# Eight-image tiles of one parity, 128+64 feature blocks and one value store a stage in a small transformer block

## The edit

The change retiles the tokens and rearranges what depends on it.

- A tile of 128 tokens now holds 16 patch positions of eight images of one parity. The features are contracted in a block of 128 rows and one of 64; the 64 rows of the two tiles of a stage lie in partitions 0 to 63 and 64 to 127 and are multiplied one behind the other, into different PSUM banks. The rows of ones are gone: biases are added in the copies out of PSUM, and `turn_biases` is gone.
- Queries and keys of a stage are one group in banks 0 and 1. ScalarE copies all keys (eight copies a stage); VectorE copies values and logits, and `spread_keys` is gone.
- The values of a stage are stored by one DMA instead of four. The first inputs come from SyncE's and ScalarE's queues.
- ScalarE clears `vd`; GpSimd does the tree path of the first six tiles and adds the output bias. The last stage is projected tile by tile into banks of its own, the output is stored tile by tile, and the idle matmuls at the start are shorter (128 columns), with others after the last projection.
- The order of the stages on each engine and the bank plan are new.

The core of the diff, cut at lines with "..." and without eight leading spaces; removed functions can be seen in the kernel above. Of the order of the calls on TensorE the new one is shown.

```diff
-FIRST = ((0, 1), (1, 3), (3, KC))
+FIRST = ((0, 1), (1, 2), (2, 4), (4, KC))
...
+qkB = ps[:, 0:2]
+valB = ps[:, 3:5, 0:E]
...
+    def store_values(s):
+        sp.wait_ge(v_copied, s + 1)
+        sp.dma_start(v_scratch[s], v_sb[:, s % 2].rearrange("p c t w -> p (c t w)")).then_inc(v_stored[s], 16)
+    def load_values(s):
+        sp.wait_ge(v_stored[s], 16)
+        if s < 2:
+            sp.wait_ge(vd_zero, s + 1)
+        else:
+            sp.wait_ge(pe_att, 2 * (s - 1))
+        for n in range(HC):
+            src = v_scratch[s].rearrange("(n b) (g w) -> n (b g) w", b=HB16, w=C)[:, :, n * HD:(n + 1) * HD]
+            sp.dma_start(vd[NT * n + 1:NT * (n + 1), s % 2, :, n * HD:(n + 1) * HD], src).then_inc(v_back[s], 16)
...
+    load_first(0)
+    load_first(2)
...
+    store_cls_values()
+    store_values(0)
+    spread_cls_values()
+    load_values(0)
+    store_values(1)
+    store_values(2)
+    load_values(1)
+    store_values(3)
+    load_values(2)
+    load_values(3)
...
+    def path_of(g):
+        pool.wait_ge(h2_added, (2, 3)[g])
+        tree_path(pool, after, g).then_inc(path_ready, 1)
...
+    def clear_values(i):
+        sc.wait_ge(idle_set, 1)
+        sc.activation(vd[:, i, :, 0:C], idle[0:KR, 0:C].unsqueeze(1).to_broadcast([KR, 2 * SB, C]), ACT.Copy).then_inc(vd_zero, 1)
...
+    def copy_keys(s):
+        sc.wait_ge(pe_qk, s + 1)
+        for n in range(QH):
+            sc.activation(patch_places(kda[:, s, n]), by_image(KA_AT, 0, P), ACT.Identity, scale=mask4[:, n:n + 1], bias=kbias[:, 0, n:n + 1])
+        for n in range(QH):
+            sc.activation(patch_places(kdb[:, s, n]), by_image(QB_AT, 64, P), ACT.Identity, scale=mask[0:64, n:n + 1], bias=kbias[0:64, 1, n:n + 1])
...
+    load_first(1)
+    load_first(3)
+    sc.dma_start(hx[0:B, TILES, 0:D], cls_tok.to_broadcast([B, D])).then_inc(in_cls, 16)
+    sc.dma_start(pos[:, 0], posb[0:P:2, 0:2].rearrange("p h d -> h p d")).then_inc(in_pos, 16)
+    sc.dma_start(pos[:, 1], posb[:, 2]).then_inc(in_pos, 16)
+    clear_values(0)
+    clear_values(1)
...
+    def copy_values(s):
+        dve.wait_ge(pe_v, s + 1)
+        if s >= 2:
+            dve.wait_ge(v_stored[s - 2], 16)
+        dve.tensor_tensor(v_sb[:, s % 2], valB[:, :, 0:D].rearrange("p t (c w) -> p c t w", c=2),
+                          bvob[:, 0:D].rearrange("p (c w) -> p c w", c=2).unsqueeze(2).to_broadcast([P, 2, 2, C]), ALU.add).then_inc(v_copied, 1)
...
+    def last_residual(i):
+        t = TILES - 2 + i
+        dve.wait_ge(pe_o, ST + i)
+        dve.wait_ge(hb_added, ST + 1)
+        dve.tensor_tensor(h2x[:, t], lastB[i], hx[:, t], ALU.add).then_inc(h2_added, 1)
...
     def values(s):
         pe.wait_ge(hT_copied, s + 1)
+        if s == 0:
+            pe.wait_ge(woT_copied, 1)
+        else:
+            pe.wait_ge(lg_ready, s)
+        if s == 1:
+            pe.wait_ge(h_added, ST)
         for t in range(2):
-            for c in range(2):
-                last = pe.matmul(valB[:, t], hnT[0:C + c, c, tokens(s) + t * P:tokens(s) + (t + 1) * P], wvx[0:C + c, c], start=(c == 0), stop=(c == 1))
+            pe.matmul(valB[:, t], hnT[:, s, t, 0:P], wq[:, 0, 2 * D:], start=True, stop=False)
+        for t in range(2):
+            R = slice(64 * t, 64 * t + 64)
+            last = pe.matmul(valB[:, t], hnT[R, s, 2, 0:P], wq[R, 1, 2 * D:], start=False, stop=True)
         last.then_inc(pe_v, 1)
...
+    def queries_keys(s):
         pe.wait_ge(hT_copied, s + 1)
         if s == 0:
-            pe.wait_ge(in_wqk, 16)
-            pe.wait_ge(bias_copied, 1)
-            pe.wait_ge(woT_copied, 1)
+            pe.wait_ge(in_wqkv, 64)
+            pe.wait_ge(hcT_copied, 1)
+            pe.wait_ge(h_added, 2)
         else:
-            pe.wait_ge(q_copied, s)
-        n = TOK if s else TOK + 1
-        for dst, col in ((qbB, 2), (qaB[s], 0)):
-            for c in range(2):
-                last = pe.matmul(dst[:, 0:n], wqk[0:C + c, c, col * P:(col + 1) * P],
-                                 hnT[0:C + c, c, tokens(s):tokens(s) + n], start=(c == 0), stop=(c == 1))
-        last.then_inc(pe_q, 1)
-    def keys(s):
-        pe.wait_ge(hT_copied, s + 1)
-        if s:
-            pe.wait_ge(kda_ready, s)
+            pe.wait_ge(qk_copied, s)
+        for col, at in ((0, QA_AT), (1, KA_AT), (2, QB_AT)):
+            w = slice(col * P, (col + 1) * P)
+            n = [P, P if s else P + 1]
+            for t in range(2):
+                pe.matmul(qkB[:, t, at:at + n[t]], wq[:, 0, w], hnT[:, s, t, 0:n[t]], start=True, stop=False)
+            for t in range(2):
+                R = slice(64 * t, 64 * t + 64)
+                last = pe.matmul(qkB[:, t, at:at + n[t]], wq[R, 1, w], hnT[R, s, 2, 0:n[t]], start=False, stop=True)
+        last.then_inc(pe_qk, 1)
...
+    def out_main(dst, s, t):
+        pe.matmul(dst, oT[:, 0, s, t].rearrange("p n b -> p (n b)"), wo[:, 0], start=True, stop=False)
+    def out_rest(dst, s, t):
+        R = slice(64 * t, 64 * t + 64)
+        return pe.matmul(dst, oT[R, 1, s, t].rearrange("p n b -> p (n b)"), wo[R, 1], start=False, stop=True)
...
+        out_main(outB[:, 0], s, 0)
+        out_main(outB[:, 1], s, 1)
+        out_rest(outB[:, 0], s, 0)
+        out_rest(outB[:, 1], s, 1).then_inc(pe_o, 1)
...
     pe.wait_ge(idle_set, 1)
+    idle_matmuls(firstB)
+    project_first()
     turn_cls()
     project_patches(1)
+    turn_hn(0)
     turn_wout()
     mean_win()
+    queries_keys(0)
+    project_patches(2)
+    turn_hn(1)
+    values(0)
     cls_values()
+    queries_keys(1)
     scores(0)
+    turn_hn(2)
     project_patches(3)
+    queries_keys(2)
+    fold_wout()
+    values(1)
+    scores(1)
+    turn_hn(3)
+    values(2)
     turn_probs(0, 0)
+    queries_keys(3)
+    values(3)
+    scores(2)
     turn_probs(0, 1)
+    turn_probs(1, 0)
     attend(0, 0)
+    attend(0, 1)
+    scores(3)
     turn_outputs(0, 0)
+    turn_probs(1, 1)
+    attend(1, 0)
     turn_outputs(0, 1)
+    turn_probs(2, 0)
+    attend(1, 1)
+    turn_outputs(1, 0)
     project_out(0)
+    turn_probs(2, 1)
     turn_outputs(1, 1)
     attend(2, 0)
     turn_probs(3, 0)
     attend(2, 1)
+    project_out(1)
+    turn_outputs(2, 0)
     turn_probs(3, 1)
     attend(3, 0)
     turn_outputs(2, 1)
     attend(3, 1)
     turn_outputs(3, 0)
     project_out(2)
     turn_outputs(3, 1)
+    project_last(0)
     project_cls()
+    project_last(1)
+    idle_matmuls([tailB] * 3)
     turn_coef(0)
     tree_out(0)
+    idle_matmuls([tailB] * 5)
     turn_coef(1)
     tree_out(1)
     turn_coef(2)
```

More of the change, by code:

```diff
@@ L33 @@
 TF = 32
-WARM = 2
-CONSTS = 12
+CONSTS = 3
+HB16 = SB // 2
+QW = P + 1
+KA_AT, QA_AT, QB_AT = QW, 0, 2 * QW
 def vit_block(nc, first_in, x_in, posb, w_qkv, w_out_in, bvo, cls_tok, w_node, small_in, out_patch, out_cls):
@@ L70, in vit_block @@
         mask4 = sb("mask4", [P, QH])
+        kbias = sb("kbias", [P, 2, QH])
+        qbias = sb("qbias", [P, 4])
         headof = sb("headof", [KR, HC])
         mhalf = sb("mhalf", [P, 3])
-        meanw = sb("meanw", [C, C])
-        idle = sb("idle", [P, 512])
+        meanw = sb("meanw", [P, P])
+        idle = sb("idle", [P, P])
         hx = sb("hx", [P, ALLT, E])
@@ L126, in vit_block @@
-        scB = ps[:, 5:8, 0:SB * NT]
[L127 to L133, removed]
+        embedB = [ps[:, 4:6, 0:D]] + [ps[:, b, 0:2 * D].rearrange("p (t d) -> p t d", t=2) for b in (1, 6, 3)]
+        firstB = [ps[:, 6, 0:P], ps[:, 6, 0:P], ps[:, 4, D:D + P], ps[:, 0, 2 * P:3 * P], ps[:, 0, 3 * P:4 * P]]
@@ new lines, in vit_block @@
+        tailB = ps[:, 0, 0:P]
+        clsTB, trB = ps[:, 0], ps[:, 2]
+        qkB = ps[:, 0:2]
+        valB = ps[:, 3:5, 0:E]
+        scB = ps[:, 5:8, 0:SB * NT]
+        meanB, woTB, w2B, vclsB = ps[:, 6], ps[:, 3:5, 0:D + P], ps[:, 5], ps[:, 2]
+        pTB = [ps[:, 2], ps[:, 3]]
+        attB = [ps[:, b, 0:4 * VW].rearrange("p (g w) -> p g w", w=VW) for b in (4, 3)]
+        oTB = [ps[:, 0], ps[:, 1]]
+        outB = ps[:, 5:7, 0:E]
+        lastB = [ps[:, 7, 0:E], ps[:, 2, 0:E]]
+        clsoB = [ps[:, 3, 0:E], ps[:, 4, 0:E]]
@@ L176, in patch_places, with by_image, tree_path, down @@
         def patch_places(ap):
-            return ap.rearrange("p (b n) -> p b n", n=NT)[:, :, 1:]
-        def by_image(ap):
-            return ap.rearrange("p (n b) -> p b n", b=SB)
+            return ap.rearrange("p (t b n) -> p t b n", t=2, n=NT)[:, :, :, 1:]
+        def by_image(at, lo, hi):
+            return qkB[lo:hi, :, at:at + P].rearrange("p t (n b) -> p t b n", b=HB16)
         TREES = ((0, 4), (4, 2), (6, 3))
+        def tree_path(eng, after, g):
+            t0, nt = TREES[g]
+            T = slice(t0, t0 + nt)
+            src = h2x[:, T, D:D + NI]
+            eng.tensor_scalar(side[:, T, :, 0], src, 0.0, None, ALU.is_le)
+            after(eng.tensor_scalar(side[:, T, :, 1], src, 0.0, None, ALU.is_gt))
+            eng.tensor_copy(path[:, T, 1:3], side[:, T, 0])
+            def down(parents, a, n):
```

(207 more changed lines are left out.)

565 lines of the change are left out of this document (214 added, 351 removed).

## What the kernel has to compute

```python
h = patches @ W + b + pos_emb                       # 64 x 16 x 192, K = 768
h = concat([cls_tok, h], axis=1)                    # 64 x 17 x 192
qkv = layernorm(h) @ w_qkv.T + b_qkv                # 12 heads of 16
o = softmax(q * 16**-0.5 @ k.T + 1.0) @ v           # within one image
h = h + o @ w_out.T + b_out
n = layernorm(h); logits = n @ weights_in.T         # 21 nodes
# walk 10 steps down a tree from node 0: next = 2*i + 1 + (logits[i] > 0), clipped to 20
h = h + sum_over_path(gelu(logit) * weights_out[node])
```

## Where the time went without the edit

| what | before |
|---|---|
| time, median of 3 runs (range) | 93.08 us (92.29 to 94.31) |
| the profiled execution's own time | 93.42 us |
| its span | 91.5 us |
| TensorE (PE) busy | 77.6 us (85%) |
| VectorE (DVE) busy | 54.7 us (60%) |
| ScalarE (ACT) busy | 32.6 us (36%) |
| GpSimd (POOL) busy | 13.6 us (15%) |
| mean granted TensorE clock | 0.926 of full speed |
| chain of waits, by engine | PE 71%, DVE 10%, SyncE's queue 5%, DMA 5%, ACT 3% |

### Profiler output for the unedited kernel

The page is one execution under the profiler, slowest core; times in us unless marked ns, Lnnn a source line. Parts: engine busy times, 40 slices in busy tenths (PEclk is TensorE's granted clock), DMA queues, the critical chain, the costliest instruction groups (busy, mean ns, idle before and its releaser), DMA issues.

```text
span 91.5 us, 2441 instructions
## 1 busy us (share of the span) xinstructions
PE 77.6 (85%) x991; PEld 63.6 (70%) x991; DVE 54.7 (60%) x152; ACT 32.6 (36%) x89; POOL 13.6 (15%) x26
## 2 busy tenths in 40 slices
PE   3999999999999997799997999985299997961450
PEld 2486879888998995788995989764287886730210
DVE  4749995960705826368610659275966465898530
ACT  5000030416900584052565924564068444030100
POOL 2039913032000032100000002000030000303000
PEclk9999999999999999999999999999555999999555
DMA  1989999500002144003154235405210000000333
GB/s 23 323 235 370 323 258 389 204 0 18 3 6 64 31 47 42 0 0 75 22 50 65 61 33 48 87 17 54 26 11 7 0 0 0 7 0 0 124 134 107
DMA packets 17886, 7.47 MB, mean 82 GB/s; under 512 B 15730, under 2 KB 16980, under 8 KB 17876
## 3 DMA queue, kind: packets, MB, share of 16 engines
q1 hardware_dynamic: 17876, 7.32, 32.6%
HBM read 5.67 MB, written 1.65 MB: 80 GB/s over the span
## 4 chain that ended last, share of the span: by engine, by line
PE 71%; DVE 10%; SPq 5%; DMA 5%; ACT 3%; issue 2%; DVEq 0%
PE ps L651 13%; PE ps L802 8%; PE ps L632 6%; PE ps L729 6%; PE ps L715 5%; PE ps L829 5%; PE ps L647 5%; PE ps L777 5%; PE ps L764 4%; SPq L222 3%; PE ps L817 3%; PE ps L741 3%; DMA vd<-v_scratch 3%; DMA v_scratch<-v_sb 2%; DVE dif L482 2%; DVE smax L479 2%
## 5 line engine op out<-in xcount | busy, mean ns | idle before, releaser
L651 PE MATMUL ps<-first,x_sb 128*128 128x192 f32 x72 | 12.3, 327 | 0.0
L651 PEld LDWEIGHTS ps<-first,x_sb 128*128 128x128 f32 x72 | 11.8, 190 | 0.2
L802 PE MATMUL ps<-vd,pT 102*32 102x102 f32 x256 | 8.5, 282 | 1.7 <-ACT pT L335 1.0
L253 POOL TENSOR_TENSOR rstd<-ve,mhalf 128x2 f32<-128x2 f32 (+1 forms) x4 | 2.9, 735 | 43.6 <-DVE ve L421 43.6
L488 DVE RECIPROCAL rinv<-ps 128x24 f32<-128x24 f32 x8 | 2.5, 307 | 11.4 <-PE ps L802 11.4
L802 PEld LDWEIGHTS ps<-vd,pT 102*32 102x32 f32 x256 | 6.6, 124 | 3.6 <-ACT pT L335 2.5
L777 PE MATMUL ps<-small,ex 128*102 128x128 f32 x32 | 6.1, 331 | 2.3 <-DVE dif L482 2.3
L729 PE MATMUL ps<-hnT,wqk 96*128 96x256 f32 (+3 forms) x32 | 7.7, 382 | 0.0
L335 ACT ACTIVATE pT<-ps 102x512 f32<-102x512 f32 x7 | 4.2, 598 | 8.6 <-PE ps L777 8.6
L632 PE MATMUL ps<-idle 128*128 128x512 f32 x8 | 5.7, 847 | 1.5 <-DVE idle L546 1.5
L715 PE MATMUL ps<-wvx,hnT 96*128 96x213 f32 (+1 forms) x32 | 6.9, 356 | 0.0
(11 more groups left out here) (106 smaller groups left out, 133.7 us busy)
## 6 DMA issues: line engine op xcount, KB each, us to landing
x_sb<-x_in SPq DMA_DIRECT2D x3, 768.0 KB, 8.8
v_scratch<-v_sb SPq DMA_DIRECT2D x16, 48.0 KB
vd<-v_scratch SPq DMA_DIRECT2D x24, 32.0 KB, 2.7
first<-first_in SPq DMA_DIRECT2D x1, 672.0 KB, 6.3
first<-first_in SPq DMA_DIRECT2D x1, 448.0 KB, 3.5
out_patch<-fin SPq DMA_DIRECT2D x1, 384.0 KB, 2.4
out_patch<-fin SPq DMA_DIRECT2D x2, 192.0 KB, 2.0
pos<-posb SPq DMA_DIRECT2D x1, 288.0 KB, 6.1
```

The lines of the kernel that those rows point to most:

```text
L651: last = pe.matmul(embedB[s][:, t], patches[s][:, k, t * P:(t + 1) * P], wtok[:, k], start=(k == 0), stop=(k == KC - 1))
L802: last = pe.matmul(attB[i][32 * j:32 * j + 32, 2 * g + c], pT[:, i, 2 * g + c, 32 * j:32 * j + 32], vd[:, s % 2, c, 8 * i + 4 * g + j], st ...
```

## A guess before measuring

TensorE was taken to bound the kernel (busy 77.6 of 91.5 us), so the sum went by what leaves its stream: 93.1 - 5.9 - 0.8 - 2.5 - 1 + 1 gives 83.9; predicted 84.0 us, 79.5 to 88.5.

## Timing with the edit

Run time went up by 35.5%.

The changed kernel takes 126.19 us (median of four runs, 125.14 to 127.16) against 93.59 us before: 1.355 times as long, 95% interval 1.345 to 1.366. The prediction, 84 us, has the wrong sign. Executions of one kernel differ in their granted clock, so the ratio and its interval use only the faster executions, while a median is over all of them.

| stretch (us) | before | after | difference |
|---|---|---|---|
| start to the first transpose of normalised patch tokens | 17.3 | 24.6 | +7.3 |
| from there to the end of the last projection | 63.2 | 74.1 | +10.9 |
| from there to the last addition of the output | 8.3 | 8.3 | 0 |
| from there to the end (output stores) | 2.7 | 17.7 | +15.0 |
| span | 91.5 | 124.6 | +33.1 |

What follows compares the result with a forecast made beforehand.

Steps and rivals of the forecast that it cites:

- the store of the values: At the third stage's scores: values return earlier with one store instead of four, counted within a gain of 2.5 us.
- The pairs of 64-row products: Values, output projection, queries and keys on TensorE: halves run at the same time, four products cost three, 5.9 us less.
- The biases: On TensorE: turning the biases, 0.84 us, goes away; counted as 0.8 us less.
- The stall in the middle: Third stage's scores: 2.4 us idle and about 1.5 us of slow clock; other stages' work between the scores gains 2.5 us.
- ScalarE's extra copies: Four more key copies a stage, near 1.9 us, and queries and keys waiting for two banks; charged 1 us.
- The tail: End of the kernel, 0.61 clock, TensorE half idle: tree paths off VectorE and idle matmuls should give 1 us.
- The way to the slow side: Halves run in turn and TensorE waits for ScalarE's eight copies in four stages: 5.9 us lost, 2 added, about 92 us.

## Afterwards

### Why the prediction was wrong

**The main cause of the outcome is the shape of two kinds of transfer, which the prediction put at nothing without giving a reason.** The change loads half of the position table and stores all patch outputs with an outermost dimension of 2 (`"p h d -> h p d"`). The stores ran at 44 to 46 GB/s with a DMA share of 0.13 to 0.14, and two of 16 DMA engines would be 0.125. With only the position load split into two loads of 64 rows at the same addresses the kernel took 110.98 us, with only the output stores given 128 outer rows 112.10 us, with both 97.19 us. The changed kernel took 126.19 us and the kernel before 93.59, so the two shapes are 29.0 of the 32.6 us lost. The reverse holds too: the kernel before, with nothing but its output stores turned into 2 x 64 rows, took 105.25 us instead of 93.17. The rule is in the Trainium skill, page "DMA: Bandwidth & Descriptors", section "Why a DMA increments its semaphore by 16 and not by 1" (the number of engines is the largest one up to 16 that divides the slowest dimensions of both sides); these runs agree with it. Of all transfers the prediction speaks only of the store of the values, one instead of four. The position load and the output stores, whose access patterns are new too, stand in no term of its sum; that is the step that failed.

**The sum began at the wrong place.** The prediction reasoned that TensorE bounds the kernel, so that the sum goes by what leaves its stream. That was true of the kernel before, but a change can make a new bound. The position table is needed by the first addition to the embedded patches, so all the work behind that addition waited for it: its landing at 20.3 us put the first transpose of normalised tokens at 24.6 us, against 17.3 us before and 15.5 us with the load mended. The idle stretch also cost clock: the granted clock was 0.50 from 20.3 to 34 us and a group of four products for queries took 1.88 us instead of 1.06. With the load mended the stretch after it, up to the last projection, was 7.2 us shorter. And the stores lie behind all work, where nothing hides them: 17.7 us from the last addition to the end, against 2.7 us before.

**TensorE's stream did not get shorter either.** The best version (both transfers mended and ScalarE's order changed, 92.81 us, fastest execution 90.74) is still far from 84 us. In that fastest execution TensorE was busy for 73.9 us without the idle matmuls, at a mean clock of 0.977; before it was 71.9 us at 0.926. The sum had taken 6.7 us off for the pairs and the biases. What this version did gain in the middle stretch (61.1 us instead of 63.2) came from waiting and clock: TensorE was idle there for 0.7 us instead of 5.3, at full clock instead of 0.95.

**The pairs of 64-row products: mechanism right, size wrong.** The prediction read from the scores' rows that products in different row halves overlap, so that four products cost three, and counted 0.41 us for the values, 0.41 us for the output projection and 0.65 us for queries and keys a stage, 5.9 us in all. They do overlap: forced into the same half, a pair takes 0.64 instead of 0.42 us and 0.92 instead of 0.56 us. Values went from 1.65 to 1.28 us a stage, a gain of 0.37 us and near the forecast; the output projection gained 0.36 us. Queries and keys got slower, from 2.61 to 3.19 us. The failed step in this term is that it took a product's cost as proportional to its columns: the new layout cuts the 256 columns of a product into two pieces of 128, and a piece with all 128 rows takes 0.32 us, not the half of 0.435 us. A product with 128 weight columns and only 21 streamed columns takes 0.33 us as well, and one with 64 weight columns and 21 streamed ones 0.22 us, so the floor looks like that of loading weights; that it is this was not tried by itself. The overlap is also less than complete: four products cost as much as 3.3 full pieces of 128 columns (1.06 us by 0.32) or 3.6 of 213 columns (1.28 us by 0.36), not three. The net gain of the pairs over both kinds of product is 0.37 + 0.36 - 0.58 = 0.15 us a stage, 0.6 us in all, not 5.9.

**The biases.** The 0.84 us for turning the biases was not measured by itself. It lies before the first transpose, which came 1.8 us earlier than before once the load was mended (15.5 instead of 17.3 us).

**The stall in the middle.** The prediction gave back 2.5 us because other work now lies between the scores, and charged 1 us for ScalarE's extra copies. In the changed kernel TensorE waits 4.1 us for ScalarE just before and between the first attention products and then has 3.6 us at half clock. The copies did cost what was forecast (1.93 us for four, 0.48 us each). The cause is neither the price nor the number of the copies but one place in ScalarE's order: an exponential that waits for a product behind the third stage's scores stands in front of a copy and eight key copies that were ready to run, and ScalarE is idle for 5.7 us. With both transfers mended and those moved ahead of it the wait was 0.5 us and the kernel took 92.81 us instead of 97.19. This is the rest of the loss, not the main part of it.

**The tail.** The 1 us forecast from tree paths on GpSimd and idle matmuls did not come: from the last projection to the last addition it is 8.3 us in both kernels, although the clock there is 1.00 in place of 0.76. The last six records of tree products took 1.07 us instead of 1.85; what took that back was not separated.

The way to the slow side that the prediction named (halves in turn, ScalarE as the chain, 92 us) was the wrong one in the main: the halves overlap, and the loss came from DMA. Its second half, TensorE waiting for ScalarE, did happen, but at one place (4.1 us) and not in four stages. The prediction had no way to the slow side that goes through a transfer.

### What to carry to other kernels

Read the access pattern of every new or changed DMA before counting anything else: an outermost dimension of 2 on one side made a 96 KB load hold up the start until 20.3 us and 768 KB of output take some 17 us at the end, and splitting the transfer by that dimension or letting the host undo the order gave back 29.0 of the 32.6 us lost. When a retiling cuts products into pieces, take the price of a piece from a row of that size, not from its share of the columns. In an engine's queue, look for an instruction that waits for late work and stands ahead of some that are ready.

### What the hardware showed that was not expected

- The stores that were not spread also held up their own issue: eight stores took 12.96 us of SyncE's queue, against 3.72 us when spread.
- The position load alone would need 2.1 us at 46 GB/s for its 96 KB (an estimate from the rate of the stores), but it landed at 20.3 us, only after the DMA share had been near 1.0 up to 18 us; in halves it took 7.3 to 7.5 us among the same other loads. That its two engines had other queues' packets to move as well is the likely reason, and was not measured.
- An fp32 product with 128 weight columns took 0.32 us with 128 streamed columns, 0.33 us with 192 (3.90 us for twelve) and 0.36 us with 213.
- The clock can fall while TensorE has no idle time. With both transfers mended it was 0.50 from 42 to 46 us, with TensorE busy for all 4.00 us; up to 41.9 us TensorE had run 2.4 us of products with 21 streamed columns. In the execution with ScalarE's order changed the same products were followed by full clock. Why was not tried.

```profile
42.00:46.00 4.00, 4.00 (x88) 2.95 (x92) 2.87 (x6) 1.40 (x4) 2.27 (x3) 0.50 0.01 4
```
